# Two attentions in one kernel: head parity picked in the copies, one output projection, scores issued in quarters, four copy buffers, and normalisation on ScalarE

## The chip, the cores and the metric

The kernel runs on one core of a Trainium2 chip. The metric is the device time of the whole program in microseconds (us); lower is better. TensorE (PE) multiplies, VectorE (DVE), ScalarE (ACT) and GpSimd (POOL) work on rows of 128 partitions, SyncE (SP) issues DMAs.

## The reference

Four layers in a row, of which the change touches two. `x` is 64 images of 196 patches, joined by 128 text rows: h has 64 x 324 rows of 128 numbers, float32.

```python
h = h + attn0(layernorm(h))   # 8 heads of 16, over the 64 images at each of 324 places, rotary positions
h = h + ffn0(layernorm(h))    # 8 experts, top 1
h = h + attn1(layernorm(h))   # 8 heads of 16 in windows of 20 rows, hop 10, within an image
h = h + ffn1(layernorm(h))    # 32 experts, each takes its best rows
# attn0: q, k turned; scores = q k^T; softmax; times v; @ Wo.T + bo
# attn1: windows normalised again, normed + mha(normed), added back at their places, divided by the count, plus x
```

## The kernel before, in words

Each layer part is a block of its own with one hand-written order per engine. Engines meet through semaphores; a `wait_ge` stops its engine, and all that stands behind it on that engine.

**Image attention** (`image_attention`, lines 257 to 629). One step `g` is a pair of 128-row tiles, that is four places of 64 images; 81 steps, three per loop round. TensorE's order (`one`, line 454): scores of g, keys of g+1, head transposes of g-1 (line 423), queries of g+1, output projection of g-1 (line 429), probability transposes of half 0 (line 440), values of g+1 (line 404), attend half 0 (line 451), probability transposes of half 1, row transposes of g+2 (line 387), attend half 1. All 128 query rows of a transposed head output hold both parities of heads: `on` has 128 rows, two sets of 64, each with only its own heads' columns filled. ScalarE copies the even set with the bias (`keep_even`, line 511) and VectorE adds the odd set (`add_parities`, line 594), which gives `ot`, the input of the output projection. VectorE also normalises rows (line 554), finds maxima and subtracts them (lines 570, 573), scales queries (line 561), divides (lines 579, 588) and adds the result to h (line 600). ScalarE does biases of keys (506), exponentials (516), copies of probabilities (521), rows (499) and values (494). POOL turns keys and queries. Matmuls are float32: each is two passes; a transpose is one.

**Window attention** (`window_attention`, lines 1196 to 1543). One step is an image, 64 in all, two per loop round. Its 32 blocks of ten rows form NGR = 8 groups ("pieces") of four blocks. For each piece n TensorE (line 1380) waits for the copies of n (`turned_in`), turns the probabilities of piece n+2 and computes its values (`turn`, lines 1351, 1352, 1354), and attends n (line 1360): 16 small matmuls of 32x32. Four pieces fill the banks `AT`; ScalarE copies them out (`heads`, line 1436), and TensorE waits for that (`o_in`) before pieces 0 and 4. The scores of the next image (line 1344, 128 small matmuls in two halves) stand in pieces 2 and 3, ahead of attending; `score_waits` makes them wait for masked queries, keys and the finished rows of the image before. The output projection of the image before (line 1376) follows piece 0: two outputs, each with two weight matrices `wo0`, `wo1` (even and odd heads' rows of wo) summed in the bank. The projections of the image after next (1330, 1331) follow piece 7. Copies `pt`, `vb` have two buffers: copying n waits until attending n-2 is done.

## Time and profile before

| | us |
|---|---|
| median of 3 runs | 4843.25 (4840.96 to 4852.88) |
| the profiled execution | 4849.77 |
| its span | 4848.0 |
| TensorE matmuls busy | 3035.9 (63%) |
| TensorE weight loads busy | 2502.8 (52%) |
| VectorE busy | 2389.5 (49%) |
| GpSimd busy | 1721.1 (36%) |
| ScalarE busy | 1418.7 (29%) |

The profile is of one execution. A share over the span is a mean over stages with different limits, so the stage windows are read first. "Busy" of a matmul runs to a modelled end, so that successive matmuls overlap; the distance of two starts is the time that one takes from its engine. A granted clock of 1.00 is 2.4 GHz, 0.50 is 1.2 GHz.

### The profile page before, as it was taken

The page shows a single profiled execution, that of the slowest core. Times are in us where ns is not written, and L with a number is a line of the kernel's source. Part 1 is how long each engine was busy: PE and PEld are TensorE (multiplying, and loading weights), DVE is VectorE, ACT ScalarE, POOL GpSimd, SP SyncE. Part 2 cuts the span into 40 slices and gives each one's busy share as a digit, 9 for nine tenths or more (in the row PEclk, how much of TensorE's full clock was granted, in tenths as well). Part 3 has the DMA queues.
Part 4 walks back from the last instruction along what each step waited for, and adds up shares of the span by engine and source line. Part 5 has one row for each costly group of instructions (what it writes and reads, how often), then busy time and mean ns, then how long its engine had stood idle before and what let it go on. Part 6 is the DMA issues. An engine that isn't in the chain of part 4 may idle for free. (4 is left out here: it accounts for less than half of the span.)

```text
span 4848.0 us, 132712 instructions
## 1 busy us (share of the span) xinstructions
PE 3035.9 (63%) x51833; PEld 2502.8 (52%) x51833; DVE 2389.5 (49%) x5664; ACT 1418.7 (29%) x3286; POOL 1721.1 (36%) x1636
## 2 busy tenths in 40 slices
PE   8677877762069916767776777777423226565655
PEld 8566766661059914555555555555322225444443
DVE  3577777766444475333333333334547899711110
ACT  0244444431024405322222222234310026411111
POOL 0244444413756601222222222221000025488887
PEclk9899999986579955887778778778775556687877
DMA  9400000001112233000000000003450000033333
GB/s 303 158 0 0 0 0 0 0 1 60 53 63 72 70 98 87 4 4 4 4 4 4 4 4 4 4 4 88 132 91 0 0 0 0 21 59 58 60 59 45
DMA packets 228282, 196.41 MB, mean 41 GB/s; under 512 B 70352, under 2 KB 197840, under 8 KB 226480
## 3 DMA queue, kind: packets, MB, share of 16 engines
q1 hardware_dynamic: 154192, 128.84, 9.1%
q0 software_dynamic: 50752, 46.50, 4.8%
q10 hardware_dynamic: 22944, 14.81, 1.0%
q8 instruction: 369, 6.05, 0.5%
q14 instruction: 25, 0.20, 0.0%
HBM read 110.33 MB, written 79.67 MB: 39 GB/s over the span
## 5 line engine op out<-in xcount | busy, mean ns | idle before, releaser
L1429 ACT ACTIVATE at_pt<-at_bank 128x160 f32<-128x160 f32 x512 | 157.0, 307 | 1019.5 <-PE at_bank L1360 1016.1
L1300 POOL TENSOR_TENSOR at_pr<-at_pr,at_inv 128x640 f32<-128x640 f32 x128 | 162.7, 1272 | 811.6 <-DVE at_inv L1511 811.6
L1351 PE MATMUL at_bank<-all_ident,at_pr 128*128 128x128 f32 x512 | 194.8, 380 | 232.0 <-ACT at_o L1436 120.2
L2153 PE MATMUL ffn_up<-ffn_xt,ffn_wu 128*128 128x324 f32 (+1 forms) x384 | 192.7, 663 | 233.3 <-DVE ffn_xt L2211 186.5
L2122 POOL DMA_INDIRECT out_dram<-ffn_y,ffn_at x192 | 304.9, 1588 | 63.9 <-issue 58.2
L2221 DVE TENSOR_TENSOR ffn_y<-ffn_yps,ffn_x 108x384 f32<-108x384 f32 x64 | 35.7, 557 | 526.5 <-DMA out_dram<-ffn_y,ffn_at 495.8
L1360 PE MATMUL at_bank<-at_pt,at_vb 32*32 32x40 f32 x16384 | 226.6, 240 | 74.9 <-issue 74.5
L360 POOL TENSOR_TENSOR at_k<-at_k,at_rope 128x256 f32<-128x256 f32 x162 | 115.0, 731 | 416.1 <-ACT at_k L506 416.1
L1354 PE MATMUL at_bank<-at_wv,at_xw 128*128 128x128 f32 x1024 | 259.0, 345 | 0.0
L1507 DVE TENSOR_REDUCE at_sums<-at_pr 128x32 f32<-128x640 f32 x128 | 104.5, 817 | 297.7 <-ACT at_pr L1423 297.7
L972 POOL DMA_INDIRECT token_out<-ffn_y,ffn_at x176 | 196.3, 1115 | 149.1 <-DVE ffn_y L1054 121.8
L1344 PE MATMUL at_bank<-at_kx,at_qm 32*32 32x30 f32 x16384 | 184.7, 194 | 98.0 <-issue 95.7
L2188 ACT ACTIVATE ffn_hid<-ffn_up,ffn_wu 128x324 f32<-128x324 f32 (+1 forms) x192 | 101.1, 530 | 490.9 <-PE ffn_up L2153 490.6
L2153 PEld LDWEIGHTS ffn_up<-ffn_xt,ffn_wu 128*128 128x128 f32 (+1 forms) x384 | 94.5, 263 | 290.5 <-DVE ffn_xt L2211 152.8
L1351 PEld LDWEIGHTS at_bank<-all_ident,at_pr 128*128 128x128 f32 x512 | 83.1, 162 | 301.2 <-issue 229.7
L1966 PE MATMUL list_acc<-list_right,list_left 128*128 128x164 bf16 x1296 | 158.2, 297 | 120.3 <-DVE list_right L1935 120.3
L1360 PEld LDWEIGHTS at_bank<-at_pt,at_vb 32*32 32x32 f32 x16384 | 151.7, 120 | 150.9 <-issue 133.7
L1344 PEld LDWEIGHTS at_bank<-at_kx,at_qm 32*32 32x32 f32 x16384 | 162.7, 107 | 121.9 <-issue 103.3
L2107 POOL DMA_INDIRECT ffn_x<-expert_rows,ffn_at x192 | 195.9, 1020 | 80.2 <-issue 57.9
L1490 DVE TENSOR_REDUCE at_bm<-at_bank 128x48 f32<-128x480 f32 x128 | 84.2, 658 | 279.8 <-PE at_bank L1344 273.6
L1354 PEld LDWEIGHTS at_bank<-at_wv,at_xw 128*128 128x128 f32 x1024 | 216.4, 261 | 0.0
L1966 PEld LDWEIGHTS list_acc<-list_right,list_left 128*128 128x128 bf16 x1296 | 136.3, 124 | 142.0 <-DVE list_right L1935 104.4
(285 smaller groups left out, 8420.3 us busy)
## 6 DMA issues: line engine op xcount, KB each, us to landing
tok_x<-in_patches_dram SPq DMA_DIRECT2D x98, 384.0 KB, 3.8
sorted_rows<-wide_turned_rows SPq DMA_DIRECT2D x11, 1056.0 KB, 14.4
ffn_x<-sorted_rows SPq DMA_DIRECT2D x88, 132.0 KB, 2.1
add_y<-token_out SPq DMA_DIRECT2D x18, 576.0 KB, 4.2
h_keep<-front_h SPq DMA_DIRECT2D x6, 1728.0 KB, 15.2
out_dram<-back_h ACTq DMA_DIRECT2D x6, 1728.0 KB, 16.3
expert_rows<-lg_xn SPq DMA_DIRECT2D x54, 192.0 KB, 2.1
ffn_wd<-in_ffn_wd_dram SPq DMA_DIRECT2D x32, 192.0 KB, 3.0
```

What stands on the lines that cost most here:

```text
L360: pool.tensor_tensor(by_nb(t), by_nb(t), turns[:, 2 + n:3 + n, :].broadcast_to([P, NP, B]), ALU.mult)\
L972: pool.indirect_dma_start(out=token_out[:, :], out_offset=bass.IndirectOffsetOnAxis(ap=at[c_][r][:, 0:1], axis=0), in_=y[c_][:, r, :], in_ ...
L1300: pool.tensor_tensor(part, part, inv[:, :, j0:j0 + SB].unsqueeze(3).broadcast_to([P, 2, SB, WIN]), ALU.mult).then_inc(weighted, 1)
L1344: last = pe.matmul(bank[own, n, 3 * HOP * j:3 * HOP * (j + 1)], qm[u][own, n * SB + j, :, :], kx[u][own, at:at + 3 * HOP], start=True, sto ...
L1351: pe.transpose(PT[n % 2][:, 0, :, :], pr[u][:, 0, GW * n + 1:GW * n + 5, :], c["ident"][:, :])
L1354: pe.matmul(V[n % 2], xw[u][:, GW * n:GW * (n + 1), :], wv[:, :], start=True, stop=True).then_inc(turned, 1)
L1360: last = pe.matmul(bank[WP * r:WP * (r + 1), 4 + w, 4 * HOP * (n % GW):4 * HOP * (n % GW + 1)], vb[n % 2][keys, WP * r:WP * (r + 1)], pt[n ...
L1429: act.activation(pt[n % 2][:, :, :, :].rearrange("p h a q -> p a h q"), PT[n % 2][:, :, :, 0:HOP], ACT.Copy).then_inc(turned_in, 1)
L1966: last = pe.matmul(acc[:, m, 0:GE * LO], left[u][:, f, m, :, :].rearrange("p a k -> p (a k)"), right[u][:, f, :, GE * m:GE * (m + 1)], sta ...
L2107: pool.indirect_dma_start(out=x[c_][:, r, :], out_offset=None, in_=rows[:, :], in_offset=bass.IndirectOffsetOnAxis(ap=at[c_][r][:, 0:1], a ...
L2122: pool.indirect_dma_start(out=out[:, :], out_offset=bass.IndirectOffsetOnAxis(ap=at[c_][r][:, 0:1], axis=0), in_=y[c_ % 2][:, r, :], in_of ...
L2153: pe.matmul(up[c_ % 2][0:M, m, 0:N], wu[v % 2][:, m * P:m * P + M], xt[c_ % 2][:, :], start=True, stop=True).then_inc(upped, 1)
```

## The change

In image attention the heads of one parity are written by the weighing to `on` as before, but the transpose becomes a matmul with `twice`, the sum of the identity's two halves, so that the result has 64 columns and holds the sum of both parities; ScalarE copies it with the bias (`evacuate_heads`), and VectorE's addition goes. Normalising goes from VectorE to ScalarE. Rows are no longer copied twice, values take two matmuls instead of four, and a few items are reordered. In window attention ScalarE's copy of the heads multiplies by a 0/1 column of its parity, twice; VectorE joins the two (`join`), and one projection with `wo` follows. Scores are issued in quarters behind attending, `turn` is split so that values come after attending, `pt` and `vb` have four buffers, and GpSimd and VectorE take their items in another order.

```diff
@@ image_attention
-        xt = s.sb("xt", [P, NP, 2, B])
+        xt = s.sb("xt", [P, NP, B])
+        shift_by = s.sb("shift_by", [P, NT])
+        twice = s.sb("twice", [P, B])
...
-                for n in range(NP):
-                    last = pe.matmul(V[:, n, :], xt[:, n, :, :], wv[:, :], start=True, stop=True)
+                for m in range(2):
+                    last = pe.matmul(V[:, m, :, :], xt[:, 2 * m:2 * m + 2, :], wv[:, :], start=True, stop=True)
...
-                    last = pe.transpose(OT[:, n, :], on[:, n, :], c["ident"][:, :])
+                    last = pe.matmul(OT[:, n, :], on[:, n, :], twice[:, :], start=True, stop=True)
...
@@ TensorE's one()
                 turn_probabilities(g, 0)
                 if after:
                     project_v(g + 1)
+                if later:
+                    turn_rows_(g + 2)
                 attend(g, 0)
                 turn_probabilities(g, 1)
-                if later:
-                    turn_rows_(g + 2)
                 attend(g, 1)
@@ ScalarE
-                act.activation(xt[:, :, :, :], XT.rearrange("p (n b) -> p n b", b=B).unsqueeze(2)
-                               .broadcast_to([P, NP, 2, B]), ACT.Copy).then_inc(xt_in, 1)
+                act.activation(xt[:, :, :], XT.rearrange("p (n b) -> p n b", b=B), ACT.Copy).then_inc(xt_in, 1)
+
+            def normalise(g):
+                wait_for(act, xt_ps, g)
+                for t in range(2):
+                    j = 2 * g + t
+                    act.activation(xn[:, t * E:(t + 1) * E], tile_of(h, j), ACT.Identity,
+                                   bias=shift_by[:, bass.ds(j, 1)], scale=rstd[:, bass.ds(j, 1)]).then_inc(normed, 1)
...
-            def keep_even(g):
+            def evacuate_heads(g):
                 act.wait_ge(ot_ps, g + 1)
-                wait_for(act, ot_in, g)
-                act.activation(even[:, :, :], OT[:, :, 0:B], ACT.Identity, bias=cols[:, 4:5]).then_inc(even_in, 1)
+                wait_for(act, y_ps, g)
+                act.activation(ot[:, :].rearrange("p (n b) -> p n b", b=B), OT, ACT.Identity, bias=cols[:, 4:5])\
+                   .then_inc(ot_in, 1)
...
             def one(g, before, after, later):
-                raise_scores(g, 0)
                 if after:
                     bias_keys(g + 1)
+                raise_scores(g, 0)
                 if before:
-                    keep_even(g - 1)
+                    evacuate_heads(g - 1)
+                if later:
+                    normalise(g + 2)
                 raise_scores(g, 1)
@@ VectorE's one()
                 shift(g, 0)
                 shift(g, 1)
-                if before:
-                    add_parities(g - 1)
                 if after:
                     rotate_queries(g + 1)
                 if before:
                     finish(g - 1)
-                if later:
-                    normalise(g + 2)
+                    count(g - 1)
                 weigh(g, 0)
-                if before:
-                    count(g - 1)
                 weigh(g, 1)
@@ window_attention
+    SCORES = {1: ((0, 0),), 2: ((0, 1),), 3: ((1, 0), (1, 1))}
-        pt = [s.sb(f"pt{u}", [P, NH, 2, HOP]) for u in range(2)]
-        vb = [s.sb(f"vb{u}", [P, E]) for u in range(2)]
-        o = s.sb("o", [P, 2, GW, 4, GW, HOP])
+        pt = [s.sb(f"pt{u}", [P, NH, 2, HOP]) for u in range(GW)]
+        vb = [s.sb(f"vb{u}", [P, E]) for u in range(GW)]
+        o = s.sb("o", [P, 2, NB, 2, HOP])
+        own_o = s.sb("own_o", [P, NB, 2, HOP])
@@ GpSimd's one()
                     spread_rows(b + 1, 1 - u)
+                if exists(b + 1):
+                    weigh(b + 1, 1 - u, 0)
                 add_rows_before(b)
                 if exists(b + 1):
-                    for k in range(NS):
-                        weigh(b + 1, 1 - u, k)
+                    weigh(b + 1, 1 - u, 1)
@@ TensorE
             def project_out(b):
-                pe.wait_ge(o_in, 2 * (b + 1))
+                pe.wait_ge(joined, 2 * (b + 1))
...
-                    for par, w in enumerate((wo0, wo1)):
-                        of = o[:, :, :, 2 * par + 1 - n, :, :].rearrange("p f k w q -> p (f k) (w q)")
-                        last = pe.matmul(Y[n], w[:, :], of, start=(par == 0), stop=(par == 1))
-                    last.then_inc(y_ps, 1)
+                    of = own_o[:, :, 1 - n, :]
+                    pe.matmul(Y[n], wo[:, :], of, start=True, stop=True).then_inc(y_ps, 1)
 
             def one(b, u):
+                scores = exists(b + 1)
                 for n in range(NGR):
                     pe.wait_ge(turned_in, 2 * (NGR * b + n + 1))
                     if n == 0:
-                        wait_for(pe, o_in, 2 * b)
+                        wait_for(pe, o_in, 4 * b)
                     if n == GW:
-                        pe.wait_ge(o_in, 2 * b + 1)
+                        pe.wait_ge(o_in, 4 * b + 2)
                     ahead = (b, u, n + 2) if n + 2 < NGR else (b + 1, 1 - u, n + 2 - NGR)
-                    if n == 2 and exists(b + 1):
+                    if exists(ahead[0]):
+                        turn(*ahead)
+                    attend(n)
+                    if n == 1 and scores:
                         score_waits(b + 1)
                     if exists(ahead[0]):
-                        turn(*ahead)
-                    if n in (2, 3) and exists(b + 1):
-                        score(b + 1, 1 - u, n - 2)
-                    attend(n)
+                        values(*ahead)
+                    for part, half in SCORES.get(n, ()) if scores else ():
+                        score(b + 1, 1 - u, part, half)
                     if n == 0 and exists(b - 1):
                         project_out(b - 1)
@@ ScalarE
-                wait_for(act, attended, m - 1)
+                wait_for(act, attended, m - GW + 1)
...
             def heads(b, f):
                 act.wait_ge(attended, NGR * b + GW * (f + 1))
-                wait_for(act, y_ps, 2 * b)
-                act.activation(o[:, f, :, :, :, :].rearrange("p k s w q -> p w (k s) q"), AT, ACT.Copy).then_inc(o_in, 1)
+                wait_for(act, joined, 2 * b - 1 + f if not isinstance(b, int) or b else 0)
+                for par in range(2):
+                    of = o[:, par, NB // 2 * f:NB // 2 * (f + 1), :, :].rearrange("p (n w) a q -> p w n (a q)", w=GW)
+                    act.activation(of, AT[:, :, :, par, :], ACT.Copy, scale=cols[:, 3 + par:4 + par]).then_inc(o_in, 1)
...
+                    if n in (3, 7):
+                        heads(b, n // GW)
                     if n in (3, 5) and exists(b + 1):
                         raise_scores(b + 1, 1 - u, (n - 3) // 2)
-                    if n in (3, 7):
-                        heads(b, n // GW)
@@ VectorE
+            def join(b, f):
+
+                dve.wait_ge(o_in, 4 * b + 2 * f + 2)
+                wait_for(dve, y_ps, 2 * b)
+                part = slice(NB // 2 * f, NB // 2 * (f + 1))
+                dve.tensor_tensor(own_o[:, part, :, :], o[:, 0, part, :, :], o[:, 1, part, :, :], ALU.add)\
+                   .then_inc(joined, 1)
+
             def one(b, u):
                 if exists(b + 1):
                     scale_queries(b + 1)
                 if exists(b - 1):
+                    join(b - 1, 1)
                     finish(b - 1)
                 if exists(b + 1):
-                    for k in range(NS):
-                        softmax(b + 1, 1 - u, k)
-                    for k in range(NS):
-                        total(b + 1, 1 - u, k)
+                    softmax(b + 1, 1 - u, 0)
+                    total(b + 1, 1 - u, 0)
+                    softmax(b + 1, 1 - u, 1)
+                join(b, 0)
+                if exists(b + 1):
+                    total(b + 1, 1 - u, 1)
```

## Rows read from the trace of the kernel before

**Rows 1.** Windows: length; busy (x) PE, PEld, DVE, ACT, POOL; PEclk; DMA share, GB/s.
```profile
205.00:1034.00 829.00, 655.10 (x6507) 571.68 (x6505) 642.14 (x1437) 382.35 (x796) 362.72 (x473) 0.99 0.01 3
1889.50:3353.50 1464.00, 1056.68 (x35580) 804.53 (x35580) 454.87 (x831) 429.44 (x1343) 362.39 (x320) 0.78 0.02 4
```
**Rows 2.** Timeline of TensorE, image attention: start, us, instruction, idle before and releaser.
```profile
603.71 1.12 PE L415 MATMUL at_bank<-at_k,at_qm 32*128 32x64 f32 x32
...
605.73 0.60 PE L423 MATMUL at_bank<-all_ident,at_on 128*128 128x128 f32 x4
606.16 0.60 PE L397 MATMUL at_bank<-at_xt,at_wq 128*128 128x256 f32 x2
...
608.75 0.71 PE L429 MATMUL at_bank<-at_wo,at_ot 128*128 128x128 f32 x4 [1.56 <-DVE at_ot L594]
609.30 0.60 PE L440 MATMUL at_bank<-all_ident,at_pr 128*128 128x128 f32 x4
...
610.67 1.11 PE L451 MATMUL at_bank<-at_vb,at_pt 128*128 128x66 f32 x8
...
614.01 1.12 PE L415 MATMUL at_bank<-at_k,at_qm 32*128 32x64 f32 x32
```
**Rows 3.** The same period on ScalarE.
```profile
606.38 0.63 ACT L516 ACTIVATE at_pr<-at_pr 128x512 f32<-128x512 f32 x1 [1.71 <-DVE at_pr L573]
607.04 0.84 ACT L506 ACTIVATE at_k<-at_bank,at_cols 128x256 f32<-128x256 f32 x2
607.77 0.48 ACT L511 ACTIVATE at_even<-at_bank,at_cols 128x256 f32<-128x256 f32 x1
608.12 0.64 ACT L516 ACTIVATE at_pr<-at_pr 128x512 f32<-128x512 f32 x1
```
**Rows 4.** The same period on VectorE.
```profile
608.27 0.42 DVE L594 TENSOR_TENSOR at_ot<-at_bank,at_even 128x256 f32<-128x256 f32 x1 [0.54 <-ACT at_even L511]
...
609.96 1.81 DVE L554 TENSOR_SCALAR at_xn<-front_h,all_mean,all_rstd 128x128 f32 x2
```
**Rows 5.** Groups by line over the span: count, busy us, mean ns, idle before.
```profile
L1376 PE MATMUL at_bank<-at_o,at_wo 128*128 128x320 f32 x512 | 188.0, 520 | 1.0 <-ACT at_o L1436 0.8
L1436 ACT ACTIVATE at_o<-at_bank 128x640 f32<-128x640 f32 x128 | 92.5, 723 | 1.3 <-PE at_bank L1360 1.3
L1592 ACT ACTIVATE back_h<-back_h,comb_drop,comb_keep 128x128 f32<-128x128 f32 x162 | 62.5, 482 | 13.0 <-DMA back_h<-h_keep 13.0
```
**Rows 6.** Waits in window attention (1900 to 3340): who for whom, us, times, longest.
```profile
PE at_bank L1351 <- ACT at_o L1436: 120.2, 62, 2.0
PE at_bank L1344 <- issue: 94.5, 68, 2.1
PE at_bank L1360 <- issue: 74.0, 32, 2.7
PE at_bank L1351 <- issue: 69.4, 31, 3.6
```
**Rows 7.** Timeline of TensorE in window attention.
```profile
2605.97 2.39 PE L1376 MATMUL at_bank<-at_o,at_wo 128*128 128x320 f32 x8
...
2614.15 1.71 PE L1344 MATMUL at_bank<-at_kx,at_qm 32*32 32x30 f32 x125 [1.56 <-issue]
2615.62 0.25 PE L1360 MATMUL at_bank<-at_pt,at_vb 32*32 32x40 f32 x1
2615.65 0.23 PE L1344 MATMUL at_bank<-at_kx,at_qm 32*32 32x30 f32 x1
2615.67 0.26 PE L1360 MATMUL at_bank<-at_pt,at_vb 32*32 32x40 f32 x1
2618.16 0.44 PE L1360 MATMUL at_bank<-at_pt,at_vb 32*32 32x40 f32 x30 [2.23 <-issue]
...
2630.89 3.96 PE L1376 MATMUL at_bank<-at_o,at_wo 128*128 128x320 f32 x8
```
**Rows 8.** DMA queues, window attention (1889.5 to 3353.5): packets, MB, share of 16 engines.
```profile
q8 instruction: 345, 5.65, 1.6%
```

More of the change, by code:

```diff
@@ L381, in _ @@
             pe.wait_ge(const_in, 16 * 10)
+            pe.wait_ge(doubled, 1)
             def turn_rows_(g):
@@ L438, in turn_probabilities @@
                     wait_for(pe, ot_in, g)
-                for n in range(NP):
-                    last = pe.transpose(PT[:, n, :], pr[:, half, n, :, :], c["ident"][:, :])
+                for r in range(2):
+                    for m in range(2):
+                        last = pe.transpose(PT[:, r, m, :], pr[:, 2 * half + r, 2 * m:2 * m + 2, :], c["ident"][:, :])
                 last.then_inc(pt_ps, 1)
@@ L449, in attend @@
                     wait_for(pe, h_in, g)
-                for n in range(NP):
-                    last = pe.matmul(AV[:, n, :, :], pt[:, half, n, :], vb[:, n, half, :], start=True, stop=True)
+                for r in range(2):
+                    for m in range(2):
+                        last = pe.matmul(AV[:, r, 2 * m:2 * m + 2, :], pt[:, half, r, m, :], vb[:, m, 2 * half + r, :, :],
+                                         start=True, stop=True)
                 last.then_inc(av_ps, 1)
@@ L547, in _ @@
             dve.wait_ge(cleared, 2)
+            dve.scalar_tensor_tensor(out=shift_by[:, :], in0=mean[:, :], scalar=-1.0, in1=rstd[:, :],
+                                     op0=ALU.mult, op1=ALU.mult).then_inc(shifts_in, 1)
+            dve.tensor_tensor(twice[:, :], c["ident"][:, 0:B], c["ident"][:, B:P], ALU.add).then_inc(doubled, 1)
             tab = rope[:, :].rearrange("p (k b) -> p k b", k=4)
-            def normalise(g):
-                wait_for(dve, xt_ps, g)
-                for t in range(2):
-                    j = 2 * g + t
-                    dve.tensor_scalar(xn[:, t * E:(t + 1) * E], tile_of(h, j), mean[:, bass.ds(j, 1)],
-                                      rstd[:, bass.ds(j, 1)], ALU.subtract, ALU.mult).then_inc(normed, 1)
             def rotate_queries(g):
@@ L1323, in _ @@
             pe.wait_ge(cleared, NCLEAR)
-            pe.wait_ge(doubled, 4)
+            pe.wait_ge(doubled, 2)
             pe.wait_ge(bv_in, 1)
@@ L1336, in score_waits, with score @@
                 wait_for(pe, z_in, 2 * (b - 1))
-            def score(b, u, n):
-                for j in range(SB):
+            def score(b, u, n, half):
+                for j in range(half * SB // 2, (half + 1) * SB // 2):
                     for r in range(PAIRS):
@@ L1345, in score @@
                                          kx[u][own, at:at + 3 * HOP], start=True, stop=True)
-                last.then_inc(scored, 1)
+                if half:
+                    last.then_inc(scored, 1)
             def turn(b, u, n):
@@ L1401, in _ @@
             for k in range(NS):
-                score(0, 0, k)
+                for half in range(2):
+                    score(0, 0, k, half)
             project(1)
-            turn(0, 0, 0)
-            turn(0, 0, 1)
+            for n in range(2):
+                turn(0, 0, n)
+                values(0, 0, n)
             images(pe, one)
@@ L1538, in _ @@
             images(dve, one)
+            join(B - 1, 1)
             finish(B - 1)
```

77 lines of the change are left out of this document (35 added, 42 removed).

## The prediction

> **What bounds the kernel now.** I read the stages first (busy time and granted clock by stretch), then TensorE's order in one period of each of the two attentions, then what its waits were put down to. The change touches two stages [rows 1]: image attention, 829 us for 81 pairs of tiles (10.2 us each) at clock 0.99, and window attention, 1464 us for 64 images (22.9 us each) at clock 0.78. Nothing else depends on their output's timing, so a microsecond saved in either is one off the end.
>
> Image attention: TensorE's period is 10.30 us (603.71 to 614.01), with one stall of 1.56 us before the output projection, put down to VectorE's sum of parities [rows 2]. It issues almost without a pause otherwise. VectorE is the engine just behind it: the sum of parities starts 4.56 us into the period, and two normalisations of 128x128 take 1.81 us [rows 4].
>
> Window attention: over the stage TensorE waited 120.2 us for `at_o` (62 times, ScalarE copying the head outputs out of the banks), and 94.5 + 74.0 + 69.4 = 237.9 us for "issue", nothing that the profile shows [rows 6]. These last waits lie inside streams of matmuls that depend on nothing: one of 1.56 us ends at 2614.15, the next, of 2.23 us, ends at 2618.16 [rows 7]. Between the two ends stand 125+1+1+1 = 128 matmuls and so 128 weight loads: 256 instructions in 4.01 us. The only traffic of the stage is queue 8, instructions: 345 packets of 5.65 MB, 16.4 KB each [rows 8], 5.4 per image. So instructions arrive in blocks of 256, and a dense stretch gets one block per 4.0 us however short its work is. TensorE issues about 1130 instructions per image (2 x 256 for scores, 8 x 64 for attending, some 100 others): 4.4 blocks, 17.7 us at that rate against the 22.9 measured. The stage is thus bound by block supply in its dense third (scores), by TensorE's work and its waits elsewhere. The Trainium skill, Advanced Engine Details and Errata, "ISA Cache", has 256 instructions to a cache line and only two lines; by that rule the trace agrees. It gives no time per line, so the sum does not use it.
>
> **Image attention, the sum.** Times from the start of the scores (t=0 at 603.71).
> - The four head transposes (0.43 us, 605.73 to 606.16 [rows 2]) become four true matmuls with 64 columns. No row has this shape here; the attending matmuls (66 columns, 8 passes, two per matmul) take about 0.94 us for four (8 passes; the row's 1.11 less the tail of 0.17 by which four transposes' 0.60 exceeds their 0.43 [rows 2]), and the V ones (128 columns) the same for four (they fill 609.30 + 0.43 to 610.67): with fp32 a pass costs 0.12 us whatever the columns. So 0.94, +0.5. Bounds: 0.43 (columns halve it) and 0.94. The queries' projection then ends at 3.84 instead of 3.33.
> - VectorE loses the sum of parities and the normalisations. ScalarE now does key biases first: the keys are there at about 2.2 (2.02, where the next group begins, and the tail), two biases take 0.73 (607.04 to 607.77), the exponential 0.66 (606.38 to 607.04), the copy of the heads 0.48 until done and 0.35 until the next [rows 3]: 2.2 + 0.73 + 0.66 + 0.48 = 4.09. The output projection starts at 4.14, not at 5.04.
> - Then projection 0.55, first probability transposes at 4.69, V with 2 matmuls instead of 4: 0.47 instead of 0.94; the row transposes moved ahead of attending (2 at 0.11): TensorE is free at 5.82. Attending needs the transposes copied: before, 1.37 us from their start (609.30 to 610.67) [rows 2], so 4.69 + 1.37 = 6.06. ScalarE puts two normalisations in between: 0.39 each (62.5 us for 162 [rows 5]), 3.96 to 4.75; VectorE's second shift was done by 4.56 - 0.54 = 4.03 [rows 4], the exponential runs to 5.4 and the copy starts at 5.41 as the transposes need. No delay, but no slack.
> - From attending to the next scores nothing changes: 614.01 - 610.67 = 3.34. The weighing (VectorE, then free) must come within 2.3 us of attending and needs 2.1. POOL's key and query work starts at 3.1 instead of 3.9 and ends 2 us before the scores. Period 9.40, saving 0.90 us, x 81 = **73 us**. Bounds: TensorE alone, 9.16 (92 us); nothing, where ScalarE is late (below).
>
> For the normalisation the trace has 128x128 from SBUF on ScalarE at 0.48 us, 0.39 apart [rows 5], against VectorE's 0.9 each here [rows 4]. The Trainium skill, VectorE: DVE Perf Modes, "The TRN2 errata", says that small ScalarE operations with SBUF sources pay a fixed extra latency (a 128-element copy measures 350 cycles); that speaks against moving them, and by it, 0.29 us each, ScalarE would be free 0.2 us earlier than I have it; the sum keeps the row.
>
> **Window attention, the sum.** Per image:
> - Output projection: 8 passes become 4. The group is busy 188.0 us over the stage [rows 5], half is **-94 us** (1.47 per image; 1.2 at the high clock, where eight take 2.39, 2.0 at the low one, where they take 3.96 [rows 7]). Reading every other ten columns of `own_o`: no row shows it; bounds 0 and, if a pass doubled, the whole 94; I take 0: the four before read pieces 40 wide with gaps between and kept to 0.28 per pass (8 in 2.39 less the tail [rows 7]).
> - The wait for `at_o` [rows 6]: the second half of the scores (256 instructions) now stands after the fourth attend and covers it, and with four copy buffers the copy no longer queues behind attending and an exponential. Heads become two copies of 320: 256 elements take 0.48 [rows 3] against 0.723 for 640 [rows 5], so 320 about 0.52, the second 0.42 after the first: 0.95 for both. Needed from the attend: 0.4 (values) + 0.2 + 0.5 (its copies) + 0.95 = 2.05; TensorE has 0.4 + 1.1 to 3 us of work. **-120 us**, with 0.3 left per image where it has less (also at the image's end).
> - VectorE adds a join (128x320, about 0.45 between a copy and the projection, queued behind the query scaling, 0.55): TensorE's turn, attend and values (0.9 to 1.4) cover all but 0.3. The wait for the finished rows comes one piece earlier and costs 0.1. With the 0.3 above: 0.7 x 64 = **+45 us**. What queues behind is TensorE's whole stream.
> - What block supply takes back. The wait for `at_o` let the next block land. Without it, blocks follow at 4.0 us: the block with the end of the scores and two and a half sparse pieces (1.2 each at this clock) holds 3.0 us of work, so about 1.0 stall per image: **+62 us**. Bounds: 0 (the pieces are slow enough) and 1.9 (all of the wait comes back, 120). Quartering the scores changes nothing by itself: pieces 1 to 3 hold 737 instructions after and 728 before.
> - The chain of weights (softmax, exponential, total, weighing) has 1.7 + 0.65 + 1.2 + 1.3 us plus evacuation and heads before the seventh piece; it is ready some 0.4 us early. 0.
>
> Sum: -94 - 120 + 45 + 62 = **-107 us**, 21.2 us per image.
>
> The profiled execution took 4849.8 us (span 4848.0). 4849.8 - 73 - 107 = 4669.8; it lay 6.5 us above the median of 4843.25, so **4663 us**.
>
> **Rivals.**
> 1. Block supply takes back the whole wait: +58, 4721 us. For it: every dense stretch already stalls after exactly 256 instructions. Against: five of eight pieces are sparse.
> 2. It takes back nothing, and fewer gaps raise the clock a little: -62 and -10, 4591 us. For it: in the sparse pieces a block of 256 lasts over three of them, 3.6 us at this clock, so its 4.0 us are almost covered. Against: the scores' tail stands in the same block.
> 3. ScalarE becomes the late engine in image attention: normalisations delay the second exponential, whose slack I worked out as nothing. At 0.9 us more between 3.96 and 6.06 all the gain is gone: 4663 + 73 = 4736 us. VectorE's normalisations took 0.9 each beside POOL; if ScalarE's did too, this is the case.
> 4. Slower: TensorE stays at its lower level through window attention. Mean 0.78 means 44% of the span there. Of 16.5 - 1.5 = 15 us busy per image [rows 1], 56% would take 1.66 times as long (3.96 over 2.39): +5.5; in the dense 45% the block rate hides it: +3.0 per image, +194 us, 4857 us. It decides where 180 of the 194 are lost, at a mean clock of about 0.52. For it: issue gaps of 2 us keep coming and the bursts of scores are cut in quarters; against: by the sum TensorE's idle time per image falls, from 1.9 + 3.7 + 0.3 to 4.7 + 0.7.
> 5. The waits' names mislead (`at_o` is not what frees TensorE) and the image part doesn't overlap: 4843.
>
> **Numbers.** 4663: 0.46; rival 1: 0.17; rival 2: 0.21; rival 3: 0.08; rival 4: 0.05; rival 5: 0.03. Range 4560 to 4770: below rival 2 by half of a full image-attention gain (19) and some clock, above rivals 1 and 3. 0.3% (15 us) is about what can be told from no change: faster 0.92, same 0.03, slower 0.05.
>
> **What would show it.** Image attention: period 9.4 us, the wait before the projection down from 1.56 to about 0.3, VectorE under 65% busy; head matmuls at 0.94 for four, or less. Window attention: 1357 us; no wait for `at_o` above 0.5 us; the projection's group at about 94 us; issue waits up from 238 to about 300; a clock near 0.78. Wrong would be: an image period over 10 us (ScalarE late), issue waits above 360 us (rival 1), a clock under 0.6 (rival 4).

## The result and the profile after

The changed kernel takes 4719.95 us (median; 4715.57 to 4729.94), against 4842.1 us for the kernel before over the same runs: ratio 0.9753, 95% interval 0.9722 to 0.9784. It is 122 us faster; 180 were forecast (4663). The range held it, the size did not: image attention gave 52 us of 73 and window attention 66 of 107. From the first to the last instruction of their lines, image attention fell from 857.6 to 805.2 us and window attention from 1477.8 to 1411.7; every other stage stayed within 1 us. Single executions of the same window attention differ: in the five profiled kernels that have it unchanged it takes 1411.7 to 1432.7 us, the changed kernel's own being the lowest.

Windows of the two stages after the change (length; busy time and instructions of TensorE, its weight loads, VectorE, ScalarE, GpSimd; granted clock; DMA share, GB/s), to set beside [rows 1]:

```profile
190.00:970.00 780.00, 703.22 (x6600) 608.90 (x6600) 480.85 (x1205) 423.64 (x964) 366.88 (x483) 0.95 0.03 12
1835.00:3233.00 1398.00, 1120.04 (x35324) 793.71 (x35324) 533.44 (x958) 455.10 (x1471) 367.98 (x320) 0.73 0.02 4
```

Both clocks are lower: 0.99 became 0.95, 0.78 became 0.73. And in the second stage TensorE is busy for longer than before (1120 against 1057 us) although four passes per image are gone. (A float32 matmul shows as two matmul instructions in the trace; each is called a pass.)

TensorE in one period of image attention after, answering [rows 2]:

```profile
610.99 1.12 PE L419 MATMUL at_bank<-at_k,at_qm 32*128 32x64 f32 x32
...
613.01 1.00 PE L427 MATMUL at_bank<-at_twice,at_on 128*128 128x64 f32 x8
613.85 0.65 PE L401 MATMUL at_bank<-at_xt,at_wq 128*128 128x256 f32 x2
...
614.98 0.71 PE L433 MATMUL at_bank<-at_wo,at_ot 128*128 128x128 f32 x4
...
616.99 1.11 PE L457 MATMUL at_bank<-at_vb,at_pt 128*128 128x66 f32 x8 [0.17 <-ACT at_pt L533]
...
619.30 1.10 PE L457 MATMUL at_bank<-at_vb,at_pt 128*128 128x66 f32 x8 [0.76 <-ACT at_pt L533]
620.34 1.12 PE L419 MATMUL at_bank<-at_k,at_qm 32*128 32x64 f32 x32
```

The projection starts 3.99 us into the period (forecast 4.14), the head matmuls take 0.84 (613.01 to 613.85; forecast 0.94), attending starts at 6.00 (forecast 6.06), and the period is 9.35 us, in its neighbours 9.26. The wait of 1.56 us is gone. ScalarE in the same period, answering [rows 3]:

```profile
614.46 0.47 ACT L522 ACTIVATE at_ot<-at_bank,at_cols 128x256 f32<-128x256 f32 x1
614.81 0.88 ACT L510 ACTIVATE at_xn<-front_h,at_shift_by,all_rstd 128x128 f32 x2
615.58 0.63 ACT L528 ACTIVATE at_pr<-at_pr 128x512 f32<-128x512 f32 x1
616.34 0.60 ACT L533 ACTIVATE at_pt<-at_bank 128x512 f32<-128x512 f32 x1
```

The normalisations take 0.77 together (0.79 forecast; so the row's 0.39 for each held, not 0.29), and ScalarE copies the probabilities about when they are there. But once in every 47.8 us a period is longer, about 10.6 us, and the windows show why (columns as above):

```profile
621.60:630.95 9.35, 8.45 (x83) 7.28 (x83) 6.06 (x16) 5.24 (x12) 4.55 (x6) 1.00 0.00 0
630.95:634.36 3.41, 3.41 (x13) 3.05 (x12) 2.47 (x4) 1.62 (x4) 1.32 (x2) 0.50 0.00 0
634.36:643.70 9.34, 8.49 (x85) 7.63 (x84) 5.41 (x15) 5.02 (x13) 4.00 (x7) 1.00 0.00 0
```

For 3.41 us the granted clock is at the lower level, without an idle time ahead of it that other periods lack. The mean period is 9.57 us; in a kernel below whose clock doesn't fall it is 9.29 (9.26, and 9.35 every third time): 0.28 x 81 = 22 us lost.

Waits of TensorE in window attention after (1850 to 3220), answering [rows 6], and the projection's group, answering the first of [rows 5]:

```profile
PE at_bank L1345 <- issue: 106.2, 76, 2.2
PE at_bank L1365 <- issue: 72.5, 71, 2.0
...
PE at_bank L1359 <- DVE wide_turned_rows L1527: 44.3, 61, 0.9
PE at_bank L1353 <- issue: 38.5, 29, 2.0
...
PE at_bank L1380 <- DVE at_own_o L1535: 3.5, 12, 0.3
...
PE at_bank L1353 <- ACT at_o L1446: 0.6, 2, 0.4
...
L1380 PE MATMUL at_bank<-at_own_o,at_wo 128*128 128x320 f32 x256 | 97.4, 510 | 6.1 <-DVE at_own_o L1535 5.2 <-issue 0.2
```

The wait for `at_o` fell from 120.2 to 0.6 us and the projection's group from 188.0 to 97.4, as forecast. The waits for instruction blocks (the three lines with "issue": 106.2 + 72.5 + 38.5) are 217 us, not 300. TensorE still halts 256 instructions (matmuls and weight loads) after the halt before, or a few less, in many places: 80 of the 172 distances between such halts in the stage are 252 to 256. Where the rest went is in TensorE's own work. A sparse piece at the lower clock, in the changed kernel, is 1.52 us from one first transpose to the next:

```profile
2575.96 0.42 PE L1353 MATMUL at_bank<-all_ident,at_pr 128*128 128x128 f32 x1
2576.18 0.42 PE L1354 MATMUL at_bank<-all_ident,at_pr 128*128 128x128 f32 x1
2576.53 0.44 PE L1365 MATMUL at_bank<-at_pt,at_vb 32*32 32x40 f32 x32
2576.89 0.80 PE L1359 MATMUL at_bank<-at_wv,at_xw 128*128 128x128 f32 x2
2577.48 0.42 PE L1353 MATMUL at_bank<-all_ident,at_pr 128*128 128x128 f32 x1
```

and in the kernel before it was 1.42:

```profile
2622.01 0.47 PE L1351 MATMUL at_bank<-all_ident,at_pr 128*128 128x128 f32 x1
2622.28 0.42 PE L1352 MATMUL at_bank<-all_ident,at_pr 128*128 128x128 f32 x1
2622.49 0.63 PE L1354 MATMUL at_bank<-at_wv,at_xw 128*128 128x128 f32 x2
2623.06 0.44 PE L1360 MATMUL at_bank<-at_pt,at_vb 32*32 32x40 f32 x32
2623.43 0.47 PE L1351 MATMUL at_bank<-all_ident,at_pr 128*128 128x128 f32 x1
```

The second transpose now costs 0.35 before the small matmuls start (2576.18 to 2576.53), where it cost 0.21 ahead of another large one; the piece as a whole is 0.10 longer. A dense piece pays again behind the scores: at the high clock a quarter takes 0.71 us in the changed kernel (2568.22 to 2568.93), where a whole half took 1.08 before (2610.26 to 2611.34 in the second cut, where its last two matmuls are mixed with the attending):

```profile
2568.22 0.75 PE L1345 MATMUL at_bank<-at_kx,at_qm 32*32 32x30 f32 x64
2568.93 0.30 PE L1353 MATMUL at_bank<-all_ident,at_pr 128*128 128x128 f32 x1
```

```profile
2610.26 1.25 PE L1344 MATMUL at_bank<-at_kx,at_qm 32*32 32x30 f32 x126
2611.34 0.20 PE L1360 MATMUL at_bank<-at_pt,at_vb 32*32 32x40 f32 x1
```

Over the middle of the stage I summed for each TensorE matmul the distance to the next start, less its idle time where that is over 0.15 us: this is called TensorE's work below, and with the waits it makes up the whole period of an image. The period is 22.8 us before and 21.8 after, of which 16.6 and 17.5 are work; without the projection (2.8 and 1.3), 13.8 and 16.2. So 2.4 us per image of work appeared that no term of the sum held: 0.76 in the scores, 0.85 in the transposes of the probabilities, 0.58 in the values, 0.34 in the projections of queries and keys, and 0.13 less in attending.

### The profile page after: what moved, and what is told of

Same layout as the page of the kernel before. It is cut to its first block and busy times, and to the rows that moved or that the text cites. A ratio compares the mean times of both kernels' runs of the same rounds, so it can differ in the third digit from the quotient of the medians.

```text
span 4728.2 us, 132690 instructions
## 1 busy us (share of the span) xinstructions
PE 3129.6 (66%) x51577; PEld 2513.4 (53%) x51577; DVE 2299.5 (49%) x5549; ACT 1481.0 (31%) x3576; POOL 1722.5 (36%) x1636
## 5 line engine op out<-in xcount | busy, mean ns | idle before, releaser
L1359 PE MATMUL at_bank<-at_wv,at_xw 128*128 128x128 f32 x1024 | 334.4, 420 | 45.1 <-DVE wide_turned_rows L1527 44.3
L1345 PE MATMUL at_bank<-at_kx,at_qm 32*32 32x30 f32 x16384 | 213.8, 202 | 109.5 <-issue 107.3
L1365 PE MATMUL at_bank<-at_pt,at_vb 32*32 32x40 f32 x16384 | 226.1, 240 | 72.8 <-issue 72.5
L1345 PEld LDWEIGHTS at_bank<-at_kx,at_qm 32*32 32x32 f32 x16384 | 183.2, 115 | 143.6 <-issue 119.4
L1365 PEld LDWEIGHTS at_bank<-at_pt,at_vb 32*32 32x32 f32 x16384 | 142.8, 120 | 213.4 <-issue 212.7
L457 PE MATMUL at_bank<-at_vb,at_pt 128*128 128x66 f32 x1296 | 181.6, 284 | 69.9 <-ACT at_pt L533 66.6
L1353 PE MATMUL at_bank<-all_ident,at_pr 128*128 128x128 f32 x512 | 189.3, 370 | 43.2 <-issue 38.5
L457 PEld LDWEIGHTS at_bank<-at_vb,at_pt 128*128 128x128 f32 x1296 | 160.1, 194 | 105.3 <-DVE at_on L601 77.6
```

Of the source, the lines that this page charges most:

```text
L457: last = pe.matmul(AV[:, r, 2 * m:2 * m + 2, :], pt[:, half, r, m, :], vb[:, m, 2 * half + r, :, :], start=True, stop=True)
L1345: last = pe.matmul(bank[own, n, 3 * HOP * j:3 * HOP * (j + 1)], qm[u][own, n * SB + j, :, :], kx[u][own, at:at + 3 * HOP], start=True, sto ...
L1353: pe.transpose(PT[n % 2][:, 0, :, :], pr[u][:, 0, GW * n + 1:GW * n + 5, :], c["ident"][:, :])
L1359: pe.matmul(V[n % 2], xw[u][:, GW * n:GW * (n + 1), :], wv[:, :], start=True, stop=True).then_inc(turned, 1)
L1365: last = pe.matmul(bank[WP * r:WP * (r + 1), 4 + w, 4 * HOP * (n % GW):4 * HOP * (n % GW + 1)], vb[n % GW][keys, WP * r:WP * (r + 1)], pt[ ...
```

## The experiments

All ratios are to the kernel before, run on the same chip; the changed kernel's is 0.9753. Differences from it are ratio differences times 4842; by the two 95% intervals each of them is uncertain by 16 to 20 us.

**Each stage alone.** The changed kernel with one of the two functions of before, whole: `window_attention` of before in the first, `image_attention` of before in the second.

> The image attention of the changed kernel with the window attention of before. Theory (the two stages are independent, the stage time after is what this part gives): image attention 805 us instead of 858, window attention unchanged at 1478; total 52 us below before, about 4790. Rival (the parts interact, through where the instruction blocks of the window loop fall): window attention differs from 1478 by more than 15 us, total outside 4775 to 4805.

> The window attention of the changed kernel with the image attention of before. Theory (independent stages): window attention 1412 us instead of 1478, image attention 858; total about 4776, and its clock in the window stage is 0.73 as in the changed kernel. Rival (interaction through block positions): window attention off 1412 by more than 15 us.

Measured: ratios 0.9871 (0.9844 to 0.9898) and 0.9878 (0.9857 to 0.9900), that is -62 and -59 us against the kernel before; together -121, the whole result. Stages: in the first, image attention 805.6 and window attention 1487.2 (9 over the kernel before); in the second, window attention 1428.1. That is 16 over the changed kernel's 1411.7 and so just over the rival's line of 15, but inside the 21 us by which this same stage differs between the five profiled kernels, so it doesn't speak for the rival. The parts add up, so each can be looked at by itself.

**Image attention: are the narrow matmuls the cause of the clock's falls?**

```diff
-        twice = s.sb("twice", [P, B])
+        twice = s.sb("twice", [P, 2, B])
...
-                    last = pe.matmul(OT[:, n, :], on[:, n, :], twice[:, :], start=True, stop=True)
+                    last = pe.matmul(OT[:, n, :], on[:, n, :], twice[:, :, :], start=True, stop=True)
...
```

> The changed kernel with the head matmuls of image attention 128 columns wide instead of 64 (both halves the same, the second left unread). Theory A (a pass costs 0.12 us whatever its columns, and the clock falls for 3.4 us in every 47.8 us because the 64-column passes leave the array little at work): the four matmuls take the same 0.84 to 0.94 us, the falls of the clock vanish, image periods are all near 9.3 and the stage is about 20 us shorter (4700). Rival B (the falls come from something else, such as the two waits of 0.76 us): falls stay, no change in time beyond 5 us. Rival C (128 columns cost more): four matmuls take over 1.0 us, each period 0.1 us or more longer, +8 us or more.

Measured: ratio 0.9759 (0.9741 to 0.9777), no difference; the stage takes 806.1 us. The four matmuls take 0.89 us instead of 0.84:

```profile
603.25 1.05 PE L427 MATMUL at_bank<-at_twice,at_on 128*128 128x128 f32 x8
604.14 0.60 PE L401 MATMUL at_bank<-at_xt,at_wq 128*128 128x256 f32 x2
```

and the granted clock falls as in the changed kernel (0.96 in 210 to 960 in both). Theory A was wrong on the falls, and right that columns hardly matter to a float32 pass here.

**Image attention: the rows turned in the wait.**

```diff
-                if later:
-                    turn_rows_(g + 2)
                 attend(g, 0)
                 turn_probabilities(g, 1)
+                if later:
+                    turn_rows_(g + 2)
                 attend(g, 1)
```

> The changed kernel with the two row transposes of image attention back behind the probability transposes of half 1, in the 0.76 us wait. At the high clock nothing changes: attending half 0 starts by the copy of its probabilities, not by TensorE (period 9.26 us). Theory (the falls of the granted clock, 3.4 us in 47.8, follow from the lone 0.76 us wait with transposes before it): they vanish, the stage is 15 to 25 us shorter. Rival (they follow from nothing in this stretch): falls stay, within 5 us of the changed kernel.

Measured: ratio 0.9716 (0.9703 to 0.9729), -18 us (-2 to -34); the stage takes 784.3 instead of 805.2. The same window in this kernel and, below it, in the changed one:

```profile
212.00:945.00 733.00, 659.09 (x6471) 570.99 (x6469) 471.32 (x1184) 411.02 (x941) 357.64 (x471) 1.00 0.00 0
```

```profile
212.00:945.00 733.00, 662.62 (x6267) 574.16 (x6267) 456.73 (x1148) 402.72 (x919) 350.15 (x461) 0.96 0.00 0
```

The clock is 1.00 in this window, and 6471 against 6267 matmuls were done in the same time. So the place of the row transposes, not the head matmuls, brought the falls; the expected -15 to -25 us came. How it brings them stays open. TensorE's idle time is about the same, 0.87 us per period here and 0.81 in the changed kernel, but here it comes in two waits of 0.30 and 0.54 instead of one of 0.76. A single longer wait isn't enough by itself: the kernel before waited for 1.56 us in every period [rows 2] and its clock stayed at 1.00 from 210 to 960.

**Image attention: normalising back on VectorE**, after adding and counting, ahead of weighing. The cut shows VectorE's order; ScalarE's two normalisations go.

```diff
                 if before:
                     finish(g - 1)
                     count(g - 1)
+                if later:
+                    normalise(g + 2)
                 weigh(g, 0)
```

> The changed kernel with image attention's normalisation back on VectorE, ahead of its weighing. Theory (VectorE's 1.8 us for two, slowed beside POOL, would make its weighing of half 0 late: after adding and counting it is free at about 6.0 us of the period and busy until 7.8, needed at 7.1): period 9.6 to 10 us, +30 to +55 us over the changed kernel. Rival (VectorE has the room: it is idle for 2.5 us of 9.26): within 15 us.

Measured: ratio 1.0252 (1.0224 to 1.0279), slower than the kernel before, +242 us over the changed one. The stage takes 1049.5 us, a period 12.7 on average. Both theories missed it. TensorE in this kernel:

```profile
609.08 0.61 PE L408 MATMUL at_bank<-at_wv,at_xt 128*128 128x128 f32 x4
610.88 0.44 PE L391 MATMUL at_bank<-all_ident,at_xn 128*128 128x128 f32 x2 [1.19 <-DVE at_xn L563]
...
623.29 0.44 PE L391 MATMUL at_bank<-all_ident,at_xn 128*128 128x128 f32 x2 [1.62 <-DVE at_xn L563]
```

The row transposes had been moved ahead of attending, and wait there for rows that VectorE normalises only after the sum with h. With all of TensorE's order behind them, the clock fell too: 0.82 in 210 to 960, where the changed kernel has 0.96. VectorE itself took only 1.2 to 1.4 us for two. Of the 3.1 us that a period is longer than in the changed kernel, this wait is 1.5 (85.2 us in 55 periods from 250 to 950); the rest goes with the lower clock and wasn't separated further. So the early place of the row transposes pays only with rows that are normalised early, as ScalarE does it; this run does not tell what the change of engine alone is worth with the old place of the transposes, and that stays open.

**Window attention: the old order.** One projection, joined heads, four buffers; but values with the turn, and scores in halves ahead of attending in pieces 2 and 3.

```diff
+                    if n == 2 and scores:
+                        score_waits(b + 1)
                     if exists(ahead[0]):
                         turn(*ahead)
+                        values(*ahead)
+                    if n in (2, 3) and scores:
+                        score(b + 1, 1 - u, n - 2, 0)
+                        score(b + 1, 1 - u, n - 2, 1)
                     attend(n)
-                    if n == 1 and scores:
-                        score_waits(b + 1)
-                    if exists(ahead[0]):
-                        values(*ahead)
-                    for part, half in SCORES.get(n, ()) if scores else ():
-                        score(b + 1, 1 - u, part, half)
```

> The changed kernel with the order of window attention's TensorE as before: values with the turn, scores in two halves ahead of attending in pieces 2 and 3. Buffers, one projection, joined heads stay. Theory (the order hides the wait for the copied heads, and block supply takes half of it back): the wait before the fifth piece returns with 1 to 1.5 us per image (shorter than 1.94, since the copies no longer queue behind an exponential), time +40 to +70 us over the changed kernel (4760 to 4790). Rival (block supply and clock take all of it back): within 15 us of the changed kernel.

Measured: ratio 0.9808 (0.9787 to 0.9829), +27 us (9 to 45), below the 40 to 70 expected. Waits between 1900 and 3100:

```profile
PE at_bank L1345 <- issue: 95.2, 64, 2.0
PE at_bank L1365 <- issue: 70.6, 41, 2.8
PE at_bank L1353 <- ACT at_o L1446: 62.5, 54, 1.2
PE at_bank L1353 <- issue: 48.4, 26, 2.7
```

The wait for `at_o` returns at 1.16 us (62.5 for 54), but TensorE's work per image, summed as above, falls from 17.5 to 16.6. So the new order saves the wait and pays for it with work of about the same size; some 27 us is what remains.

**Window attention: two buffers instead of four.**

```diff
-        pt = [s.sb(f"pt{u}", [P, NH, 2, HOP]) for u in range(GW)]
-        vb = [s.sb(f"vb{u}", [P, E]) for u in range(GW)]
+        pt = [s.sb(f"pt{u}", [P, NH, 2, HOP]) for u in range(2)]
+        vb = [s.sb(f"vb{u}", [P, E]) for u in range(2)]
```

> The changed kernel with two copies of the probabilities and values in window attention instead of four. Theory (the new order alone hides the wait for the copied heads; the other two buffers matter only where a copy would wait for attending of two pieces before, which ends before the values of this piece are there): within 15 us of the changed kernel. Rival (the buffers carry the gain): +30 us or more, with waits for at_pt or at_o of 0.5 us and more per image.

Measured: ratio 0.9753 (0.9727 to 0.9779), the changed kernel's own, and 0.2 us of waiting for `at_o` in all of 1900 to 3100. The four buffers bring nothing that can be measured in this order.

**Window attention: the projection doubled.**

```diff
+                    pe.matmul(Y[n], wo[:, :], of, start=True, stop=True)
                     pe.matmul(Y[n], wo[:, :], of, start=True, stop=True).then_inc(y_ps, 1)
```

> The changed kernel with each output projection of window attention issued twice (the second overwrites the first): eight passes instead of four again. It measures the term of 94 us. Theory (the projection stands in a sparse stretch of TensorE, on the path): +75 to +95 us over the changed kernel (ratio to before about 0.992 to 0.996). Rival (TensorE's busy time there keeps the granted clock up or gives block supply time, so part of the 94 is won back): +30 to +60 us, with a mean clock in the stage above 0.74.

Measured: ratio 0.9806 (0.9786 to 0.9826), +26 us (8 to 44): by its middle less than even the rival had, and far from the 75 to 95 of the theory. The window 1950 to 3000 in this kernel and, below, in the changed one:

```profile
1950.00:3000.00 1050.00, 853.45 (x26382) 606.12 (x26383) 398.06 (x713) 338.21 (x1093) 273.71 (x238) 0.78 0.02 4
```

```profile
1950.00:3000.00 1050.00, 844.61 (x26535) 597.55 (x26534) 402.66 (x722) 341.75 (x1105) 277.15 (x241) 0.73 0.02 4
```

With the four passes back, the clock is back at 0.78, its mean before the change, and nothing else differs: here the passes keep it up. Summed as above, the projection takes 2.4 us per image instead of 1.3, all other work of TensorE 15.7 instead of 16.2. The waits for blocks are a smaller part of it: 176.9 us in 1900 to 3100 (71.4 + 69.1 + 36.4) where the changed kernel has 191.3 (90.5 + 64.8 + 36.0), 0.2 us per image less. So a term of 94 us was worth about 26 on the path. And at an equal clock of 0.78 the work without the projection is 15.7 here and 13.8 in the kernel before: 1.9 of the 2.4 us are the order's own, and about 0.5 the lower clock's.

**Window attention: one block less per image.** Scores of every other block of ten rows are left out in all images but the first (stale ones stand in their place): 64 matmuls, 256 instructions with their passes and weight loads.

```diff
-            def score(b, u, n, half):
+            def score(b, u, n, half, step=2):
...
-                for j in range(half * SB // 2, (half + 1) * SB // 2):
+                for j in range(half * SB // 2, (half + 1) * SB // 2, step):
...
-                    score(0, 0, k, half)
+                    score(0, 0, k, half, 1)
```

> The changed kernel that leaves out every other block's score matmuls in all images but the first: 64 matmuls of 128 less per image, 256 instructions, one block. The scores of those blocks are stale. Theory (block supply bounds the dense third: a block takes 3.7 to 4.0 us where TensorE needs 1.4): issue waits fall by 2 to 2.5 us per image and the stage by 3 to 3.8 us per image, 190 to 240 us in all. Rival (TensorE's own work bounds it): only the work goes, 0.7 x 2 us per image at most, 90 us or less.

Measured: ratio 0.9323 (0.9309 to 0.9338), -208 us, 3.3 us per image, within 190 to 240. Waits in 1900 to 3100 (the stage ends at 3029):

```profile
PE at_bank L1353 <- issue: 78.4, 31, 3.5
PE at_bank L1359 <- DVE wide_turned_rows L1527: 40.3, 58, 0.9
...
PE at_bank L1365 <- issue: 15.0, 27, 1.1
...
PE at_bank L1345 <- issue: 12.1, 30, 0.9
```

The two waits inside the small matmuls (L1345, L1365) fell from 155.3 (90.5 + 64.8) to 27.1 us, from 2.8 to 0.4 us per image. What is left, behind L1353, comes once in two images: the jump back of the loop. These waits, and the halts 256 instructions apart, are the evidence for the reading of the prediction that the supply of instructions in blocks of 256 bounds the dense third. The 208 us alone are not, because more than the block went. Per image, waits for blocks fell by 1.7 us, but TensorE's work fell by 2.5: 1.4 in the scores that are left out and the rest as the clock rose from 0.73 to 0.80. Against this, new waits for `at_pr` and `at_o` cost 1.0. So the expectation's number came by another sum than its own, and its rival had put too little on work.

**Window attention: one change of form per piece.** Turn, values, attend, scores; scores in whole halves behind pieces 2 and 3.

```diff
-    SCORES = {1: ((0, 0),), 2: ((0, 1),), 3: ((1, 0), (1, 1))}
+    SCORES = {2: ((0, 0), (0, 1)), 3: ((1, 0), (1, 1))}
...
                     if exists(ahead[0]):
                         turn(*ahead)
-                    attend(n)
-                    if n == 1 and scores:
+                    if n == 2 and scores:
                         score_waits(b + 1)
                     if exists(ahead[0]):
                         values(*ahead)
+                    attend(n)
```

> The changed kernel with window attention's pieces ordered turn, values, attend, scores, with the scores in whole halves behind pieces 2 and 3, so that matmuls of 128x128 and of 32x32 tiles follow each other in one change of form per piece instead of two. Theory (splitting turn and values costs TensorE, by the trace 15.8 us of work per image against 13.8 before, projection apart, in part by these changes of form): low-clock pieces take 1.41 us instead of 1.52, scores 1.1 instead of 1.4 per half; 0.9 to 1.5 us per image, 60 to 95 us less than the changed kernel, about 4640 on the first chip's scale. Rival (the added work is the lower clock alone, and block supply takes back what is saved): within 20 us of the changed kernel.

Measured: ratio 0.9644 (0.9629 to 0.9659), -53 us, a little under the 60 to 95 expected. A piece at the lower clock takes 1.41 us, as in the kernel before. TensorE's work per image is 16.1 us instead of 17.5, the wait for the finished rows is down from 38.9 to 7.4 us in 1900 to 3100 (that is a second gain, which the expectation did not name), and block supply takes back most of both:

```profile
PE at_bank L1345 <- issue: 122.4, 74, 2.7
PE at_bank L1365 <- issue: 76.9, 57, 2.1
PE at_bank L1353 <- issue: 74.9, 28, 3.6
```

274.2 us against 191.3 in the same window. Per image (period 21.3 and 21.8 us): work -1.5, rows -0.6, blocks +1.4, joined heads +0.2. The edit changes the order of turn and values and the quarters at once; which of the two gave how much wasn't tested.

**Both orders, and a longer loop round.** The first has the two reorderings that gained; the second also runs four images per round:

```diff
-            with eng.Fori(1, B // 2 - 1) as i:
-                for u in range(2):
-                    one(2 * i + u, u)
+            with eng.Fori(0, (B - 4) // 4) as i:
+                for u in range(4):
+                    one(4 * i + (2 + u), u % 2)
```

> The changed kernel with both reorderings that gained: rows of image attention turned behind the probabilities of half 1, and window attention's pieces in the order turn, values, attend, scores. Theory (independent stages): -18 - 53 = -71 us from the changed kernel, ratio to before 0.9605 (0.959 to 0.962). Rival (they share something, such as block positions): off by more than 10 us.

> As e12_both_orders, with four images per round of window attention's loop instead of two: half as many jumps back. The waits of TensorE at the loop's start were about 2.3 us each in every second image. Theory (each jump costs a block fetched for nothing and one waited for): -25 to -35 us from e12_both_orders. Rival (the jump hides block supply that the next stretch then waits for): within 10 us.

Measured: ratios 0.9614 (0.9591 to 0.9637) and 0.9495 (0.9473 to 0.9518): -67 us as expected, and a further -58, twice what was expected. The waits at the loop's start halved (75.9 us for 29 to 41.2 for 14, behind L1353). The period fell from 21.15 to 20.25 us: waits for blocks are 269.7 us over 1200 us in the one and 239.3 in the other, 4.8 and 4.0 per image, and work is down by 0.4 per image. The queue that brings the instructions shows what a jump back costs. Its packets of 16.4 KB in 1900 to 3100, in the first and in the second:

```profile
q8 instruction: 311, 5.10, 1.9%
q8 instruction: 295, 4.83, 1.8%
```

That is 5.5 and 5.0 blocks per image, where the 1129 instructions of an image fill 4.4. Half as many jumps (one in four images instead of one in two) saved half a block per image: each jump costs about two blocks beyond those that TensorE runs (1.1 for half a jump in the one kernel, 0.6 for a quarter in the other), not the one that the expectation had fetched for nothing. The last kernel takes 4604 us where the kernel before takes 4846.

## Why the prediction was right or wrong

- **Which engine bounds each stage, and the blocks of 256.** Right: TensorE halts 256 instructions apart, and one block less per image took 2.4 us of 2.8 of the waits inside the small matmuls away. The prediction counted 4.4 blocks per image from the instructions and 5.4 from the queue [rows 8], and didn't ask for the difference; it is what the jumps back fetch.
- **Image attention, the sum.** Right to 0.14 us per period: 9.26 us at the high clock where 9.40 was worked out; head matmuls 0.84 for 0.94, ScalarE's queue as laid out. Rival 3 (ScalarE late) did not come.
- **"The row transposes moved ahead of attending (2 at 0.11)".** This step failed. It was counted by its time alone, and it brings the clock down for 3.4 us in every 47.8: 22 us by the periods, 21 by the stage when it is undone. Without it the stage gives 73 us, the forecast, and that to the microsecond is luck: by its periods (10.30 to 9.29) it would be 82, and the start and end of the stage, which no term of the sum held, lose 9.
- **Output projection, -94 us.** The mis-sized term. The group's time was right (188.0 to 97.4), its worth on the path was 26 us (8 to 44), because the lower clock of the rest comes with it (0.78 with the passes, 0.73 without).
- **The wait for `at_o`, -120 us.** Right in itself: 0.6 us left. The four buffers were named as part of the reason and are none; the order does it.
- **Joins and waits for rows, +45 us.** Too large: 44.3 us are waited for the finished rows and 3.5 for the joined heads, but at the same place of the image TensorE had waited before, for copies of the probabilities that landed 0.2 us after the rows were finished (2609.64 and 2609.44 in the image of [rows 7]). Rows 6 leave this line out (1900 to 3340), and the sum counted it nowhere:

```profile
PE at_bank L1351 <- ACT at_pt L1429: 36.3, 59, 0.7
```

- **What block supply takes back, +62 us.** It took nothing: 237.9 before, 217.2 after. TensorE's own work had grown into its place: where the order with one change of form per piece took 1.5 us of work away again, the waits for blocks rose by 1.4.
- **Missing: the order's own price.** "Quartering the scores changes nothing by itself" was said of block supply and was wrong for TensorE: splitting turn and values, and scores in quarters, cost 2.4 us of work per image together with the lower clock, 154 us over 64 images, the largest single error of the sum. The kernel with one change of form per piece has 16.1 us of work instead of 17.5.
- **Rival 4 (lower clock), 0.05.** Its mechanism is part of the answer. From 0.78 to 0.73 the clock went about a fifth of the way to the 0.52 that it had to reach, not enough to turn the sign.

Put together for window attention, per image times 64: -92 (projection) - 124 (`at_o`) - 16 (blocks) + 6 (rows) + 4 (join) = -222; with +154 of other work that is -68, against the -66 measured. So two errors of the sum pulled against each other: 62 us of block supply that weren't paid, and 154 of work that nothing held.

The kernel with both reorderings comes closest to what the sum counted: window attention takes 1365.7 us there (-112; -107 forecast), image attention 783.7 (-74; -73 forecast), and the whole 0.9614 of the time before (-187; -180 forecast). Its window half is in part luck too. Summed in the same way, `at_o` gives -124 and blocks +61, as forecast; but the projection gives -73 and not -94, rows and joins -17 and not +45, and other work that nothing held +47.

## What to carry to other kernels

Where a wait ends inside a run of instructions that depend on nothing, count the instructions from one such wait to the next: if one number keeps coming back (256 here), the instruction supply bounds the stretch, and fewer instructions or fewer jumps back shorten it. Price a reordering also by the forms of matmul that it makes neighbours and by the clock that it leaves, in the same way as an added instruction. A term read as busy time of a group is its worth on the path only if the clock stays; doubling that group in an experiment shows it. And where an experiment gives the expected number, sum the work and the waits once more: the 208 us came of other parts than expected.

## What was not expected of the hardware

- A granted clock that falls for 3.41 us in every 47.8 with no idle time above 0.8 us ahead of it, and stays at 1.00 when two transposes move by 1.9 us within the period, and in the kernel before with a wait of 1.56 us in each period.
- More work raising the clock: 0.73 without and 0.78 with four more passes of 320 columns per image, at +26 us (8 to 44) instead of about +94.
- A step from a 128x128 transpose to matmuls of 32x32 tiles takes 0.35 us at the lower clock, to another 128x128 one 0.21; a piece with two such changes takes 1.52 us, with one 1.41 or 1.42.
- A jump back of the loop that costs two blocks of 256 instructions: 5.5 blocks per image with one jump in two images, 5.0 with one in four.
- VectorE's normalisation of 128x128 took 0.94 us on average in image attention, where a GpSimd operation on tiles ran beside all but 4 of 162, and 0.34 for those 4 and in the stages where none ran. In the run that brings it back to VectorE it took 1.03 beside one (80) and 0.34 without (82).
- Columns hardly matter to a float32 pass with a full weight load: 0.105 us with 64 and 0.11 with 128.
